# A top-2 mixture of experts: from all eight experts for every token to rows sorted by expert, in 92 slot tiles

## Chip, cores and metric

The kernel runs on one core of a Trainium2 chip. The metric is device time in microseconds (us) of one execution. TensorE is called PE here, VectorE DVE, ScalarE ACT, GpSimd POOL and SyncE SP, as in the profile.

## What is computed

The input is x, 4 sequences of 1024 rows with 256 columns, in float32. Four blocks follow each other, each added to x: a cross-attention with 16 heads over 77 keys (block 1), a quantised feed-forward block with 768 inner columns (block 2), a second cross-attention whose output is normalised (block 3), and a mixture of experts (block 4). The change touches block 4 and the code around it:

```python
gate_scores = softmax(einsum('bsd,ed->bse', x, Wg) + bg)        # 8 experts
topk_scores, topk_idx = top_k(gate_scores, 2)
expert_outputs = einsum('bsd,eod->bseo', x, W) + b              # all 8, 256x256 each
selected = take_along_axis(expert_outputs, topk_idx)
output = sum(selected * topk_scores)                            # two of the eight count
x = x + output                                                  # x was layer-normalised on the way in
```

## The kernel before

The 4096 rows are 32 tiles of 128 rows (P = 128, NT = 32), and x stays in SBUF (`xs`) throughout. Each engine has a hand-written program; between the engines only semaphores order the work. Products of float32 precision are made of float32r products: both operands are split into a high part and the remainder (low), and three products are added (high x high, low x high, high x low). With a contraction over 256 = KT x 128 that is six matmuls for one product. ACT makes the high part by a copy that casts, DVE the low part by a subtraction.

**Stages.** `finish` (line 214) runs the end of block 2 (`down`), block 3 (`attention1`, line 1205) and block 4 (`moe`, line 2431) in one block of code, and interleaves their steps by hand: `steps(a, n)` advances the attention by n steps on that engine, `steps(m, n)` the experts. Block 3 makes one tile in one step t, from t = -5 to 33, as a software pipeline. On PE a step is: transposes of the probabilities (`probs_T`, L1316), scores of tile t + 2 in four groups of six matmuls with 320 columns (L1297), transposes of the normalised rows of tile t + 3 (L1346), and the product with the folded values, 30 matmuls with 256 columns (L1367). ACT casts the transposed probabilities (L1380), takes 16 exponentials with a sum for each tile (L1390) and copies the results (L1418, L1423). DVE takes maxima (L1521), remainders, sums and the statistics of two layer norms (L1574, L1566, L1586, L1593). POOL scales the probabilities (L1468), takes the power -1/2 (L1461) and adds the normalised output to x (L1479, L1481). The three score banks S, the bank X, three banks R and the bank Y fill all eight banks of PSUM.

**Weights of block 4.** `MoeWeights` (line 1616) loads the eight 256x256 matrices over SP (L1643), and PE transposes them in the steps t = 24 to 30 of block 3 (`mw.transpose`); ACT and DVE make `m_wh` and `m_wl`. The gate's weights lie behind them in `m_wh`, split as well.

**Experts.** `moe` handles one tile per step. DVE normalises the row tile (L2715, L2721), PE transposes it (L2543), ACT and DVE split it (L2593, L2704), PE makes the gate's logits (L2519, four small matmuls) and then all eight experts: `experts(t, q)` is six matmuls with 512 columns, two experts at once, for q = 0 to 3 (`product`, L2495). A softmax and a top-2 on 8 columns (L2655 to L2697) give a gate `g` with six zeros. DVE adds four experts, weighted, to x (L2643), ACT weights the other four (L2571), POOL adds these up (L2611, L2614), and one matmul brings the weighted biases (L2556). Tiles 4 to 27 run in a hardware loop of two tiles. SP writes the output two tiles at a time (L2630). Block 4 starts as soon as PE is through with block 3, and the last tile's output ends the program.

**Queues.** Every engine's instructions run in order, DMA issues included: an engine that waits to issue a DMA dispatches nothing behind it. In this part all DMAs are issued from SP. POOL issues none.

Of the kernel before, what the change touches and what calls it, by code (L numbers as in the profile page):

```python
# [11 lines left out]
U8 = mybir.dt.uint8  # L12
ACT = mybir.ActivationFunctionType
# [3 lines left out]
P = 128  # L17
# [18 lines left out]
NE = 8  # L36

# [104 lines left out]
def _program(nc, stack, x, ctx_kv, mask, w, out):  # L142
# [16 lines left out]
    def col(a, t, n=1):  # L159
# [5 lines left out]
    s_vw, s_go = stack.enter_context(nc.semaphore("vw")), stack.enter_context(nc.semaphore("gout"))  # L165
    nneg = sbuf(stack, "nneg", [P, B])
# [16 lines left out]
    mw = MoeWeights(nc, sem, fold, w, ident)  # L183
    att = attention1(nc, sem, down, xt, dict(ident=ident, mhalf=mhalf, nneg=nneg, s_vw=s_vw, s_go=s_go, vscr=vscr,
                                             fold=fold, mw=mw))
    experts = moe(nc, sem, att, xs, xt, col, dict(w, ident=ident, mhalf=mhalf, mw=mw), out)
# [27 lines left out]
def finish(nc, down, att, experts):  # L214
# [3 lines left out]
    with nc.Block() as block:  # L218
# [7 lines left out]
        def _(pe):  # L226
# [17 lines left out]
        @block.scalar  # L244
        def _(act):
            d, a, m = down.scalar(act), att.scalar(act), experts.scalar(act)
            steps(d)
            steps(a, 5 + NT - 2)
            steps(m, 3)
            steps(a, 1)  # L250
            steps(m, 1)
            steps(a, 2)
            steps(m, 1)
            steps(a)
            steps(m)

        @block.gpsimd
        def _(pool):
            a, m = att.gpsimd(pool), experts.gpsimd(pool)
            steps(a, 5 + NT - 3)  # L260
            steps(m, 1)
            steps(a, 1)
            steps(m, 1)
            steps(a, 1)
            steps(m, 2)
            steps(a, 2)
            steps(m, 1)
# [4 lines left out]
        def _(dve):  # L272
# [10 lines left out]
            steps(a, NT - 4)  # L283
            steps(m, 1)
            steps(a, 1)
            steps(m, 1)
            steps(a, 1)
            steps(m, 1)
            steps(a, 1)
            steps(m, 1)  # L290
            steps(a, 1)
            steps(m, 1)
            steps(a, 1)
# [911 lines left out]
def attention1(nc, sem, down, xt, c):  # L1205
# [17 lines left out]
    s_vw, mw, fold = c["s_vw"], c["mw"], c["fold"]  # L1223
# [6 lines left out]
    with ExitStack() as st:  # L1230
        ps = [st.enter_context(nc.psum_tensor(f"a1_ps{i}", [P, 512], F32)) for i in range(8)]
        S, X, R, Y = ps[0:3], ps[3], ps[4:7], ps[7]
        fold.at, place = fold.work, fold.place
# [24 lines left out]
        rest = [(2 * NWT + i, S[i // 2][:, i % 2 * D:(i % 2 + 1) * D]) for i in range(2 * NE + 1 - 2 * NWT)]  # L1258

        def filled(n):  # L1260
            return min(n - n % 2 + 2, 2 * NE + 1)
# [8 lines left out]
        def sync(sp):  # L1270
# [4 lines left out]
            for b in range(1, B):  # L1275
# [1486 lines left out]
```

## Time and profile before

| | us |
|---|---|
| median of 3 runs (lowest, highest) | 1114.54 (1112.24, 1116.98) |
| the profiled execution: its time | 1115.72 |
| the profiled execution: its span, first to last instruction | 1114.0 |
| PE busy | 1045.0 (94% of the span) |
| DVE busy | 904.9 (81%) |
| ACT busy | 732.5 (66%) |
| POOL busy | 467.6 (42%) |
| data moved by DMA | 82.70 MB |

Busy time is the union of an engine's instructions in time; register, branch, semaphore and DMA-issuing instructions are not in it. A mean duration in a row is that of one instruction from start to end, and neighbours on PE overlap, so that the distance between two of them is shorter than the mean. "PEclk" is the granted clock of PE as a share of the full 2.4 GHz; its other level is 1.2 GHz. A DMA row tells the time from its issue to its landing; an issue row of a queue (SPq) tells how long the issuing instruction took.

### The profile page before, as it was taken

How to read it: one execution, taken by the hardware profiler on the slowest of the kernel's cores; microseconds unless marked ns; L12 is line 12 of the kernel's file. 1: busy time of each engine (PE TensorE's matmuls, PEld its weight loads, DVE VectorE, ACT ScalarE, POOL GpSimd, SP SyncE). 2: the span in 40 equal slices, each digit the busy share in tenths (PEclk: the TensorE clock that was granted, in tenths of full speed). 3: DMA queues.
4: the chain of work that ended last, by engine and by line, in shares of the span. 5: the costliest groups of instructions: out<-in, count | busy, mean ns of one | idle time of the engine just before them, and what ended most of it. 6: DMA issues, size and time to landing. Idle time of an engine off the chain costs nothing.

```text
span 1114.0 us, 21548 instructions
## 1 busy us (share of the span) xinstructions
PE 1045.0 (94%) x6538; PEld 887.5 (80%) x6538; DVE 904.9 (81%) x2506; ACT 732.5 (66%) x2360; POOL 467.6 (42%) x529
## 2 busy tenths in 40 slices
PE   7999999998799889778899999999999999999997
PEld 6877878878588667444799999999999878888876
DVE  6899998886776699987667678777887688888885
ACT  2667777673355889678977789888988633333333
POOL 2345454442000488544001356566655544333343
PEclk9999999997799999798799999999999999999999
DMA  9000000000224386699401411011100000000000
GB/s 286 4 1 2 1 1 2 1 2 1 90 113 184 135 281 249 207 356 347 124 1 53 124 51 37 13 49 48 49 1 2 1 9 22 19 19 19 19 19 29
DMA packets 49787, 82.70 MB, mean 74 GB/s; under 512 B 4359, under 2 KB 35423, under 8 KB 49695
## 3 DMA queue, kind: packets, MB, share of 16 engines
q1 hardware_dynamic: 48319, 80.78, 21.3%
q10 hardware_dynamic: 1376, 0.79, 0.3%
q8 instruction: 46, 0.75, 0.3%
q14 instruction: 46, 0.38, 0.1%
HBM read 45.66 MB, written 35.90 MB: 73 GB/s over the span
## 4 chain that ended last, share of the span: by engine, by line
PE 44%; DVE 4%; issue 1%; ACT 1%; POOL 1%; DMA 1%; DVEq 0%; POOLq 0%; ACTq 0%
PE m_ps L2495 13%; PE a_ps L1367 10%; PE a_ps L1297 10%; PE f_ps L2396 5%; PE a_ps L1316 3%; PE m_ps L2519 1%; DMA k_raw<-vw_scratch 1%; PE m_ps L2543 1%; PE a_ps L1346 1%; DVE m_xl L2704 1%; ACT a_U L1390 0%; PE m_ps L2531 0%; PE a_ps L1681 0%; DVE m_g L2691 0%; ACT VW_high L562 0%
## 5 line engine op out<-in xcount | busy, mean ns | idle before, releaser
L1390 ACT ACTIVATE a_U<-a_ps,a_mx 128x78 f32<-128x78 f32 x512 | 159.9, 381 | 4.1 <-DVE a_mx L1521 1.8
L1390 ACT ACTIVATION_READ_ACCUMULATOR a_U<-a_ps,a_mx 128x1 f32 x512 | 133.0, 261 | 0.0
L1521 DVE TENSOR_REDUCE a_mx<-a_ps 128x4 f32<-128x320 f32 x128 | 62.0, 485 | 39.5 <-PE a_ps L1297 39.4
L2578 ACT ACTIVATE m_ex<-m_ls 128x8 f32<-128x8 f32 x32 | 6.7, 209 | 128.9 <-DVE m_ls L2667 128.9
L2611 POOL TENSOR_TENSOR m_half<-m_half 128x512 f32<-128x512 f32 x32 | 41.0, 1282 | 117.2 <-ACT m_half L2571 117.2
L1468 POOL TENSOR_TENSOR a_U<-a_U,a_rc 128x1280 f32<-128x1280 f32 x32 | 74.6, 2332 | 26.6 <-DVE a_rc L1511 26.6
L2495 PE MATMUL m_ps<-m_wh,m_xh 128*128 128x512 f32 x256 | 85.6, 415 | 0.0
L1461 POOL TENSOR_TENSOR a_xrs<-a_xve,mhalf 128x1 f32<-128x1 f32 x32 | 19.7, 617 | 156.3 <-DVE a_xve L1593 156.3
L984 PEld LDWEIGHTS a_ps<-vals,a_PT 128*128 128x128 f32 x640 | 79.7, 199 | 2.2 <-issue 0.4
L2495 PE MATMUL m_ps<-m_wh,m_xl 128*128 128x512 f32 x256 | 80.0, 393 | 0.0
L2495 PE MATMUL m_ps<-m_wl,m_xh 128*128 128x512 f32 x256 | 79.7, 392 | 0.0
L984 PE MATMUL a_ps<-vals,a_PT 128*128 128x34 f32 (+1 forms) x640 | 77.4, 279 | 0.0
L1098 DVE TENSOR_SCALAR a_U<-a_ps 128x320 f32<-128x320 f32 x128 | 59.2, 483 | 21.7 <-PE a_ps L891 12.7
L2254 POOL TENSOR_SCALAR f_sg<-f_sg 128x1024 f32<-128x1024 f32 x24 | 29.4, 1225 | 100.5 <-ACT f_sg L2141 100.3
L2643 DVE SCALAR_TENSOR_TENSOR xs<-m_ps,m_g,xs 128x256 f32 (+1 forms) x128 | 61.2, 478 | 11.7 <-PE m_ps L2495 9.1
L1297 PE MATMUL a_ps<-k_high,a_xnT 128*128 128x320 f32 x256 | 66.6, 341 | 3.5 <-ACT a_U L1390 3.5
L1047 ACT ACTIVATE a_U<-a_U,a_mx 128x80 f32<-128x80 f32 x256 | 67.6, 346 | 0.0
L1380 ACT CAST a_PT<-a_ps 128x512 fp32r<-128x512 f32 (+1 forms) x96 | 46.1, 517 | 32.3 <-PE a_ps L1316 32.2
L1060 POOL TENSOR_TENSOR a_xrs<-a_xve,mhalf 128x1 f32<-128x1 f32 x32 | 21.4, 669 | 109.1 <-DVE a_xve L1174 109.1
L1043 ACT ACTIVATE a_U<-a_U 128x640 f32<-128x640 f32 x32 | 23.6, 737 | 64.9 <-POOL a_U L1068 64.9
L1068 POOL TENSOR_TENSOR a_U<-a_U,a_mx 128x320 f32<-128x320 f32 x64 | 45.7, 718 | 31.7 <-DVE a_mx L1103 31.7
L1297 PE MATMUL a_ps<-k_low,a_xnT 128*128 128x320 f32 x256 | 58.4, 309 | 0.0
(273 smaller groups left out, 3358.0 us busy)
## 6 DMA issues: line engine op xcount, KB each, us to landing
up_scratch<-f_ub SPq DMA_DIRECT2D x24, 512.0 KB, 3.2
f_ul<-up_scratch SPq DMA_DIRECT2D x24, 512.0 KB, 5.8
key_scratch<-p_keys SPq DMA_DIRECT2D x8, 640.0 KB, 6.7
k_raw<-key_scratch SPq DMA_DIRECT2D x8, 640.0 KB, 5.3
k_raw<-vw_scratch SPq DMA_DIRECT2D x4, 1280.0 KB, 5.9
vw_scratch<-p_vw SPq DMA_DIRECT2D x15, 320.0 KB, 6.0
h_scratch<-f_hh SPq DMA_DIRECT2D x8, 512.0 KB, 2.7
h_scratch<-f_hl SPq DMA_DIRECT2D x8, 512.0 KB, 3.1
```

The lines of the kernel that those rows point to most:

```text
L984: last = pe.matmul(PV[:, h0 * E0:(h0 + nh) * E0], PTs[t.p][:, j, :], pr.vals[:].rearrange("p b s e -> p (b s e)")[:, bass.ds(t.batch * (NS ...
L1047: last = act.activation(v, v, ACT.Exp, bias=mx[nxt.p][:, h:h + 1])
L1098: dve.tensor_scalar(U[a.p][:, g * QW:(g + 1) * QW], S[sb[g]][:, 0:QW], CLAMP, -CLAMP, ALU.min, ALU.max).then_inc(s_clip, 1)
L1297: last = pe.matmul(bank(a, g)[:, 0:QW], x_[a.p][:, k, :], k_[a.batch % 2][:, k, g * QW:(g + 1) * QW], start=(n == 0), stop=(n == 3 * KT - 1))
L1367: last = pe.matmul(Y[:, 0:D], p_[t.p][:, j, :], v_[:, j, :], start=(n == 0), stop=(n == 3 * NJ - 1))
L1380: act.copy(PTs[t.p][:, js[0]:js[-1] + 1, :].rearrange("p j n -> p (j n)"), R[k][:, 0:len(js) * P]).then_inc(s_PTe, 1)
L1390: last = act.activation(U[a.p][:, h * KP:h * KP + NKEY + 1], bank(a, g)[:, (h % 4) * KP:(h % 4) * KP + NKEY + 1], ACT.Exp, bias=mx[a.p][:, ...
L1468: pool.tensor_tensor(heads(U[a.p]), heads(U[a.p]), rc[a.p][:].unsqueeze(2).broadcast_to([P, H, KP]), ALU.mult).then_inc(s_N, 1)
L1521: dve.tensor_reduce(mx[a.p][:, 4 * g:4 * g + 4], bank(a, g)[:, 0:QW].rearrange("p (h k) -> p h k", k=KP), AX.X, ALU.max, negate=True).then ...
L2396: last = pe.matmul(Y[j][:, 0:D], lhs, w_[:, 2 * u + k, :], start=(u == 0 and o_ is oh and w_ is dTh and k == 0), stop=(u == UC - 1 and w_ ...
L2495: last = pe.matmul(o_, x_[a.p][:, k, :], w_[:, k, cols], start=(n == 0), stop=(n == 3 * KT - 1))
L2643: dve.scalar_tensor_tensor(xt(t), X[e // 2][:, (e % 2) * D:(e % 2 + 1) * D], g[t.p][:, e:e + 1], xt(t), ALU.mult, ALU.add).then_inc(s_acc, 1)
```

## The change

**Routing moves into block 3.** A new class `Routing` runs beside the attention, some steps behind it. For every tile: DVE's statistics and normalisation three to five steps after the tile (`choices`), a store of the normalised tile to DRAM (`store`, SP), two transposes on PE (`turn`), a copy on ACT (`copies`), two full-float32 matmuls with 8 columns for the logits (`logits`), and one addition on DVE. The tiles form four groups of 8, 10, 8 and 6. Once for each group: 28 small DVE operations in four consecutive steps (`top_two`, `slots`), most of which wait for the one before through a semaphore (`link`), two small exponentials on ACT, and 1 + n small matmuls on PE (`ranks`, prefix sums by a triangular matrix and by ones). They give each row's two positions in a list sorted by expert, in which each expert starts on a multiple of 128; a group of n tiles has 2n + 7 slot tiles, 23 + 27 + 23 + 19 = 92 in all.

**Rows travel through DRAM.** In step 3 ACT issues four DMAs that clear the 92 slot tiles (92 x 128 KiB). SP reloads each normalised tile from DRAM into one of four buffers, and POOL scatters it twice by indirect DMA, once for each chosen expert (`send`): 64 scatters of 128 rows with 1 KiB. The sends of tile t are set for step START + GROUPS + 11 + j, from step 19 on; POOL's last ones come after the attention.

**Experts.** `moe` is new: for each slot tile, two transposes, a split (ACT, DVE), and on PE a bias matmul and six matmuls with 256 columns, whose weights are addressed by a register that holds the slot's expert. PE reads the registers of a group (23, 27, 23, 19) from SBUF ahead of its first slot. ACT copies the result, SP stores it two slots at a time, and SP loads the slot tiles four at a time. POOL gathers the two result rows of every row by 64 more indirect DMAs (`fetch`), a group's only after all of its slots are stored, into a ring of 6 buffers; DVE adds them to x with the gate as scale (`combine`, two operations for each tile), and SP writes out one tile at a time. All of it is written out, with no loop.

```diff
+GROUPS = (8, 10, 8, 6)
+SLOTS = [2 * n + NE - 1 for n in GROUPS]
+NBACK = 6
 # finish, tensor
-            steps(a, NT - 2)
-            steps(m, 3)
-            steps(a, 1)
-            steps(m, 2)
-            steps(a, 1)
+            steps(a, NT + 1)
             steps(m, 1)
             steps(a)
             steps(m)
 # attention1: tensor
+                if g == 2:
+                    rt.spare_read(pe, a.t0 - 3)
+                if g == 3:
+                    rt.logits(pe, a.t0 - 2)
...
+                rt.turn(pe, t.t0)
 # attention1: scalar
+                    probs(t, 0)
+                    probs(t, 1)
+                rt.copies(act, t.t0)
+                if t.ok():
+                    probs(t, 2)
 # attention1: gpsimd, vector
+                rt.moves(pool, t)
+                rt.choices(dve, t)
+class Routing:
+    def clear_slots(self, act):
+        act.wait_ge(self.s_zero, 1)
+        for g in range(NG):
+            act.dma_start(self.xd[g].rearrange("(i p) d -> p i d", p=P),
+                          self.zero[:].unsqueeze(1).broadcast_to([P, SLOTS[g], D])).then_inc(self.s_zero, 16)
+    def copies(self, act, t):
+        if t == 3:
+            self.clear_slots(act)
...
+    def send(self, pool, t):
+        g = GROUP[t]
+        pool.wait_ge(self.s_zero, 1 + 16 * NG)
+        pool.wait_ge(self.s_again[t % self.NR], 16 * (t // self.NR + 1))
+        pool.wait_ge(self.s_slot, 2 * g + 1)
+        for i in range(2):
+            pool.indirect_dma_start(
+                out=self.xd[g], out_offset=bass.IndirectOffsetOnAxis(ap=self.slot[:, i, t:t + 1], axis=0),
+                in_=self.xr[t % self.NR][:], in_offset=None).then_inc(self.s_sent[t % self.NR], 16)
+    def choices(self, dve, t):
+        if t >= 7:
+            dve.wait_ge(self.s_E, 4 * min(t + 3, NT))
...
 # moe: tensor
+                if i == FIRST_SLOT[g]:
+                    pe.wait_ge(rt.s_slot, 2 * g + 2)
+                    where[g] = nc.values_load_multi_w_load_instructions(
+                        rt.expert[0:1, i:i + SLOTS[g]], engines=[mybir.EngineType.PE], ...)[1]
+                e = bass.ds(where[g][i - FIRST_SLOT[g]], D)
+                pe.wait_ge(s_xl, i + 1)
...
+                pe.matmul(o_, rt.ones[0:32, :], mw.be[:, e], start=True, stop=False)
+                for x_, w_ in ((xh, mw.wh), (xl, mw.wh), (xh, mw.wl)):
+                    for k in range(KT):
+                        last = pe.matmul(o_, x_[i % NH][:, k, :], w_[:, k, e], start=False, stop=(n == 3 * KT - 1))
+            for i in range(NST):
+                product(i)
+                if i + AHEAD < NST:
+                    turn(i + AHEAD)
+                rt.logits(pe, STEP0 + i)
+                rt.turn(pe, STEP0 + i)
 # moe: vector, COMBINE: tile 0 at slot 31, 8 at slot 59, 18 at slot 81, then one every 2 slots
+            def combine(t):
+                dve.wait_ge(s_back[t % NBACK], 32 * (t // NBACK + 1))
+                dve.scalar_tensor_tensor(x_, back[t % NBACK][:, 0, :], rt.gate[:, 0, t:t + 1], x_, ALU.mult, ALU.add)
+                dve.scalar_tensor_tensor(x_, back[t % NBACK][:, 1, :], rt.gate[:, 1, t:t + 1], x_, ALU.mult, ALU.add)
+            for i in range(NST):
+                low(i + 2)
+                rt.choices(dve, STEP0 + i)
+                if i in COMBINE:
+                    combine(COMBINE[i])
 # moe: gpsimd
+            for t in range(STEP0, STEP0 + 3):
+                rt.moves(pool, t)
+            for t in range(tail + 2, START[3]):
+                rt.send(pool, t)
+            for t in range(START[1]):
+                fetch(t)
+            for t in range(START[3], NT):
+                rt.send(pool, t)
+            for t in range(START[1], NT):
+                fetch(t)
```

## Rows read from the trace of the kernel before

**Rows 1.** Busy time of each engine (instructions) by stretch, then granted clock, DMA share, GB/s:
```profile
core 0: us, PE busy (x) PEld busy (x) DVE busy (x) ACT busy (x) POOL busy (x), PEclk, DMA share, GB/s
2.00:20.00 18.00, 14.53 (x79) 11.49 (x78) 12.46 (x54) 3.48 (x8) 4.27 (x16) 0.91 1.00 302
650.00:800.00 150.00, 149.84 (x1155) 147.05 (x1154) 121.37 (x334) 134.03 (x672) 95.52 (x87) 1.00 0.16 46
886.00:914.00 28.00, 25.99 (x161) 22.75 (x162) 23.30 (x96) 7.29 (x25) 11.67 (x17) 1.00 0.00 1
914.00:1100.00 186.00, 184.46 (x899) 148.75 (x898) 163.43 (x702) 63.35 (x227) 73.11 (x86) 1.00 0.06 20
```

**Rows 2.** The chain that ended last, in order of time: start, length, what
```profile
652.91 3.56 PE a_ps L1367 x30
...
661.45 3.55 PE a_ps L1367 x30
...
886.32 3.86 PE a_ps L1367 x30
...
1086.47 2.77 PE m_ps L2495 x12
```

**Rows 3.** The same chain, short pieces around both stages:
```profile
624.33 0.22 PE a_ps L1346 x2
...
890.18 0.34 PE m_ps L2519 x4
...
1075.21 0.05 issue
...
1082.80 0.12 PE m_ps L2556
```

**Rows 4.** The page's costliest groups: busy us, mean ns of one, idle before:
```profile
L2611 POOL TENSOR_TENSOR m_half<-m_half 128x512 f32<-128x512 f32 x32 | 41.0, 1282 | 117.2 <-ACT m_half L2571 117.2
L1468 POOL TENSOR_TENSOR a_U<-a_U,a_rc 128x1280 f32<-128x1280 f32 x32 | 74.6, 2332 | 26.6 <-DVE a_rc L1511 26.6
...
L984 PE MATMUL a_ps<-vals,a_PT 128*128 128x34 f32 (+1 forms) x640 | 77.4, 279 | 0.0
...
L2643 DVE SCALAR_TENSOR_TENSOR xs<-m_ps,m_g,xs 128x256 f32 (+1 forms) x128 | 61.2, 478 | 11.7 <-PE m_ps L2495 9.1
```

**Rows 5.** Groups of ACT and DVE instructions in block 3, same columns:
```profile
L1423 ACT CAST a_xnT<-a_ps 128x256 fp32r<-128x256 f32 x11 | 4.4, 404 | 0.0
L1418 ACT COPY a_yb<-a_ps 128x256 f32<-128x256 f32 x11 | 4.2, 382 | 0.0
...
L1574 DVE BATCH_NORM_STATS2 a_stats<-xs 128x6 f32<-128x256 f32 x10 | 4.1, 406 | 0.0
L1566 DVE TENSOR_SCALAR a_xn<-xs,a_xag,a_xrs 128x256 f32<-128x256 f32 x10 | 4.0, 401 | 0.0
...
L1511 DVE RECIPROCAL a_rc<-a_den 128x16 f32<-128x16 f32 x11 | 2.8, 253 | 0.4
...
L1586 DVE BATCH_NORM_AGGREGATE a_xag<-a_stats 128x2 f32<-128x6 f32 x10 | 1.5, 149 | 0.0
```

**Rows 6.** The DMA-issuing instructions of SP's queue, the program's first 21 us:
```profile
0.82 0.43 SPq L870 DMA_DIRECT2D ctx<-in_ctx  x1
...
6.95 5.18 SPq L1723 DMA_DIRECT2D f_raw<-in_L_ffn_w_down  x1
12.17 8.28 SPq L867 DMA_DIRECT2D xs<-in_x  x3
```

**Rows 7.** DMA issues by tensor: count, KB each, median us from issue to landing
```profile
k_raw<-key_scratch SPq DMA_DIRECT2D x8, 640.0 KB, 5.3
...
out<-xs SPq DMA_DIRECT2D x16, 256.0 KB, 2.1
```

**Rows 8.** One DVE line at two times in block 4, in order of time:
```profile
1004.98 1.01 DVE L2721 TENSOR_SCALAR m_xn<-xs,m_ag,m_rstd 128x256 f32 x1
...
1012.14 0.41 DVE L2721 TENSOR_SCALAR m_xn<-xs,m_ag,m_rstd 128x256 f32 x1 [0.15 <-DVE m_stats L2715]
```

More of the change, by code:

```diff
@@ L36 @@
 NE = 8
+GROUPS = (8, 10, 8, 6)
+NG = len(GROUPS)
+START = [sum(GROUPS[:g]) for g in range(NG)]
+GROUP = [g for g in range(NG) for _ in range(GROUPS[g])]
+SLOTS = [2 * n + NE - 1 for n in GROUPS]
+FIRST_SLOT = [sum(SLOTS[:g]) for g in range(NG)]
+NST = sum(SLOTS)
+NBACK = 6
 def tile_heads(j):
@@ L165, in _program @@
     s_vw, s_go = stack.enter_context(nc.semaphore("vw")), stack.enter_context(nc.semaphore("gout"))
+    s_sent = [stack.enter_context(nc.semaphore(f"sent{i}")) for i in range(Routing.NR)]
+    s_back = [stack.enter_context(nc.semaphore(f"back{i}")) for i in range(NBACK)]
     nneg = sbuf(stack, "nneg", [P, B])
@@ L282, in _ @@
             steps(d)
[L283 to L293, printed above, removed]
+            steps(a, NT)
             steps(m, 1)
@@ L1354, in body @@
                     scores(nxt, 3)
+                elif t.t0 >= 0:
+                    rt.logits(pe, t.t0)
                 if t.ok():
@@ new lines, in scalar, with high, result @@
+        def scalar(act):
+            def high(i):
+                if i >= NST:
+                    return
+                act.wait_ge(s_T, i + 1)
+                if i >= NH:
+                    act.wait_ge(s_E, i - NH + 1)
+                act.copy(xh[i % NH][:].rearrange("p k n -> p (k n)"), T[i % len(T)]).then_inc(s_xh, 1)
+            def result(i):
+                u, j = UNIT_OF[i]
+                act.wait_ge(s_E, i + 1)
+                if j == 0 and u >= NY:
+                    act.wait_ge(s_stored[u % NY], 16 * (u // NY))
+                act.copy(ys[u % NY][:, j, :], Y[i % len(Y)]).then_inc(s_y, 1)
+            high(0)
+            high(1)
+            yield
+            for i in range(NST):
+                high(i + 2)
+                result(i)
+                rt.copies(act, STEP0 + i)
+                yield
@@ new lines, in gpsimd, with fetch @@
+        def gpsimd(pool):
+            def fetch(t):
+                g = GROUP[t]
+                if t == START[g]:
+                    last = UNIT_OF[FIRST_SLOT[g] + SLOTS[g] - 1][0]
+                    for b in range(NY):
+                        pool.wait_ge(s_stored[b], 16 * ((last - b) // NY + 1))
+                if t >= NBACK:
+                    pool.wait_ge(s_done, 2 * (t - NBACK + 1))
+                for i in range(2):
+                    pool.indirect_dma_start(
+                        out=back[t % NBACK][:, i, :], out_offset=None, in_=yd[g],
+                        in_offset=bass.IndirectOffsetOnAxis(ap=rt.slot[:, i, t:t + 1], axis=0)
+                    ).then_inc(s_back[t % NBACK], 16)
+            for t in range(STEP0, STEP0 + 3):
[8 more added lines that the diff above has]
+                fetch(t)
+            yield
```

826 lines of the change are left out of this document (485 added, 341 removed).

## The prediction

> **What bounds the kernel now.** I read the stretches first. In the attention (650 to 800 us) PE is busy 149.8 of 150 us, ACT 134.0, DVE 121.4, POOL 95.5; in the expert stage (914 to 1100) PE 184.5 of 186 us and DVE 163.4 [rows 1]. Both stages are bound by PE at the full granted clock. The chain agrees: it goes from product to product on PE. Two neighbouring attention products start 661.45 - 652.91 = 8.54 us apart, the last one ends at 886.32 + 3.86 = 890.2 us, and twelve expert matmuls with 512 columns take 2.77 us, 0.231 each [rows 2]. So the chain holds 890 us up to the end of the attention and 224 us after it. DMA is nearly idle in the expert stage, a share of 0.06, which 20 GB/s fill [rows 1].
>
> **The attention after the change.** PE gets per tile two transposes, 0.22 us as L1346's pair [rows 3], and two full-float32 matmuls, 2 x 77.4 / 640 = 0.24 us by L984, which has 34 columns instead of 8 [rows 4]. Over some 26 steps that is 12 us. With 1 + n small matmuls for each of the first groups, 0.34 / 4 = 0.09 us each as the logits of L2519 [rows 3], some 3 us, it makes **15 us**, all on the path, as PE has no idle time to give.
>
> DVE gets per tile statistics 0.41, normalisation 0.40, aggregation, epsilon and the logit addition 3 x 0.15, together 1.26 us [rows 5]. It has 121.4 / 17.6 = 6.9 us of work in a step of 8.54 [rows 1, 2], so 8.2 in a step that PE makes 9.0. That fits. The group's 28 small operations don't: at 0.25 us, as L1511 [rows 5], and 0.05 for the semaphore between them [rows 3], they are 8.4 us in four steps, 2.1 a step, which makes 10.3 against 9.0. Ten such steps lie in the attention: 13 us at most, none if the operations fall into holes. I take **8**. The added wait of `choices` (for the exponentials of tile t + 2) stands ahead of the next step's first maximum; `sums` of the next step waited for the same exponentials before, so it costs nothing while DVE has its slack, and is inside the 8 where it has none. ACT's new copy is 0.40 [rows 5] on 134.0 / 17.6 = 7.6 us, within 9.0: nothing, as long as PE bounds. POOL has 5.4 us of a step and gets 0.6.
>
> **The clearing DMAs** are the term that I look at hardest. In step 3 ACT issues 92 x 128 KiB = 11.5 MiB in 1 KiB pieces. An issue normally takes 0.43 us, but with transfers queued it takes as long as the data: three loads of 1 MiB took 8.28 us to issue, 2.76 each, and one of 768 KiB 5.18 [rows 6]. The first MiBs passed quickly (about 2 were in flight when the issues became slow). So ACT is held for (11.5 - 2) x 2.76 = 26 us; by the 302 GB/s of that stretch [rows 1] it is 33. ACT's exponentials are behind the issue, and PE, DVE and POOL need them within a step, so the whole pipeline stops. ACT's slack of about 1 us a step gives next to nothing back. Bounds: 2 us (four normal issues) and 33. Nearest is the same instruction under load: **28 us**. What SP loads at the time is needed some steps later.
>
> So the attention ends at 890 + 15 + 8 + 28 = **941 us**.
>
> **The experts on PE.** A 256-column matmul costs 3.56 / 30 = 0.119 us [rows 2], no more per column than with 512, and the bias one is like L2556's 0.12 [rows 3]. A slot is 7 x 0.119 + 0.22 = 1.05 us, 92 slots 97 us. Against this stand 32 tiles of 186 / 28 = 6.6 us. Full tiles would be 64; the padding makes 28 of the 92.
>
> The register loads are 92 reads from SBUF by PE's own sequencer, ahead of the group that waits for them, so PE is idle in them. No row has one. From below a semaphore's hop, 0.05 us [rows 3], from above an issue by SP, 0.43 [rows 6]: 5 to 40 us. It is nearer to the short step of a sequencer than to an instruction that writes descriptors; I take 0.15, **14 us**. The Trainium skill, Runtime: NRT & Kernel Launch, section Instruction fetch mechanics, has about 200 ns for each register; by it the term would be 18 us. No row shows it. Addressing by register inside the matmuls is set at nothing: L2643, whose x is addressed by a register in the loop and not outside, has one mean of 478 ns [rows 4]. Above, 0.2 us a slot, 18 us.
>
> ACT's two copies are 0.79 us a slot and DVE's split and half a tile's addition 0.41 + 0.48 = 0.89 [rows 4, 5]: both under 1.05. In the first nine slots DVE also has five tiles' routing and the rest of two groups' chores, about 14 us on top of 4, in the time of 9.5: **8 us** of PE waiting. The start costs 2. PE ends at 941 + 97 + 14 + 8 + 2 = 1062.
>
> **The tail.** After the last slot: copy 0.4, store landing 2.1 to 5.3 [rows 7], twelve gathers for group 4 one behind the other on POOL, landing 2.1 to 5.3, two additions 0.96 [rows 4], output 2.1 [rows 7]. With the gather's price below that is 0.4 + 2.5 + 14.4 + 2.5 + 1 + 2.1 = 23: 1085.
>
> **POOL and DMA beside it.** No row has an indirect DMA. Below, SP's issue at 0.43 us [rows 6]; above, POOL's longest pass, 2.33 [rows 4]. It has to read and use 128 addresses one by one, so it is nearer to POOL's pass over 128x512, 1.28 [rows 4], than to SP's issue of a regular pattern; I take **1.2 us**. The 26 sends by step 32 add 2.4 us to POOL's 6.0 in each step: 8.4 of 9.0, hidden. After the attention there remain 38 scatters and 64 gathers: 102 x 1.2 = 122 us, 941 + 7 (until the drain steps are over) + 122 + 8 (landing, addition, output) = 1078. DMA has to move in that time 92 slot loads, 92 result stores, 36 scatters, 64 gathers, 18 reloads and 32 outputs, 334 x 128 KiB = 43.8 MB: 145 us at 302 GB/s [rows 1], 115 at the 380 of the 2.76 us per MiB [rows 6], against some 145 us. So three resources are nearly equally loaded and wait for each other in turns (DVE's `combine` is ahead of the next split, SP's reloads are ahead of stores); I add 2 us.
>
> The sum is 1087 us of span. The profiled execution took 1.7 us more than its span (1115.72, 1.2 above the median of 1114.54), so **1088 us**: 2.4% less. The expert stage gains 224 - 146 = 78 us, and the attention gives back 51.
>
> **Rivals.** (A) The clearing doesn't hold ACT, if a queue takes long store-only DMAs in full: for it, only four issues; against it, the rows with three. Then 28 - 1 us less: **1060**. (B) **POOL becomes the bound, slower than before.** The same DVE operation took 1.01 us and 0.41 us within a few steps, the long one while POOL worked [rows 8]: the two hold each other up at SBUF. If an indirect DMA costs 1.8 us, the chain is 941 + 7 + 184 + 8 = 1140, and sends in the attention (3.6 + 6.0 against 9.0) add 9: **1150**. It decides from (1113 - 956) / 102 = 1.54 us on. The Trainium skill, SBUF — State Buffer, section Who interferes with whom, says that a VectorE instruction in a two-port mode locks out the descriptor writing of GpSimd's DMAs; the normalisations of block 4 are of this kind. By it the rival has its mechanism, and the trace agrees that the two collide, not on the size. (C) PE's registers bound: 0.43 us a load and 0.2 in each slot are 26 + 18 us more, **1132**; nothing in the trace speaks for it but that nothing prices it. (D) The DVE chores and the clearing cost nothing and a gather takes 0.6 us: 1040, the low side. (E) That the change doesn't do what it says would leave eight experts' matmuls in place; the diff removes them all, and I give it nothing.
>
> **Chances.** About 0.5% (6 us) is what a measurement of this kernel can tell from no change. Forecast 0.52 (own range 1068 to 1112), A 0.14, B 0.20, C 0.12, D 0.02. Faster by over 0.5% means below 1109: nearly all of the forecast's case, A and D: 0.48 + 0.14 + 0.02 = 0.64. Same (1109 to 1120): 0.08, from the upper edge of the forecast and the lower of B and C. Slower: 0.28. The range takes in A's better half and B's lower half: 1052 to 1142.
>
> **What would show each step.** Right: a hole of 26 to 33 us on ACT and PE near 655 us (624 + 3 x 8.54 and a bit), with an ACTq issue of that length; attention products 9.0 us apart after step 7 and up to 10.3 in the group steps; slots 1.05 us apart with idle PE of 3 to 4 us ahead of slots 23, 50, 73; gathers 1.2 us apart on POOL; a last store some 23 us after the last matmul. Wrong: DVE's `combine` waiting for gathers for more than 10 us in all (B), PE idle between the matmuls of one slot (C), no hole on ACT (A). If the clock falls below 1.00 in the hole or between slots, the matmuls behind cost up to twice their time; the sum has nothing for that.

## The result, and the profile after

The changed kernel takes 1173.5 us (median of four runs, 1169.5 to 1176.2) against 1115.8 us before (1112.2 to 1119.8; a fourth run has joined the three of the table above): a ratio of 1.0514, 95% interval 1.0465 to 1.0563. It is slower by 5%, where I had forecast 2.4% less. The profiled execution has a span of 1172.4 us.

The stretches of the changed kernel, with the columns of [rows 1] (time, then busy us of PE, PEld, DVE, ACT and POOL, granted clock, DMA share, GB/s):
```profile
650.00:800.00 150.00, 124.87 (x947) 121.85 (x944) 106.52 (x319) 104.96 (x516) 79.08 (x82) 0.92 0.37 118
850.00:960.00 110.00, 102.65 (x781) 99.68 (x780) 98.82 (x279) 76.70 (x373) 79.25 (x83) 0.97 0.17 56
965.00:1005.00 40.00, 36.06 (x136) 29.05 (x136) 20.08 (x83) 8.70 (x29) 19.98 (x23) 0.51 0.49 150
1020.00:1035.00 15.00, 8.45 (x42) 6.84 (x43) 2.12 (x5) 2.89 (x9) 9.63 (x10) 0.73 0.76 236
1040.00:1060.00 20.00, 20.00 (x128) 15.88 (x127) 10.23 (x25) 9.07 (x28) 14.55 (x15) 1.00 0.92 285
```
PE is idle for 25 of 150 us in the first stretch, where it was idle for 0.2 [rows 1], and for 7 of 110 in the second. The third is the seam between attention and experts: PE is busy, but the granted clock is 0.51, which is the lower of TensorE's two levels (1.2 GHz instead of 2.4). The fourth holds a group boundary. In the last everything runs at full clock, with DMA busy 0.92 of the time, where it was 0.06 before.

ACT and its queue in step 3 (start, length, what, and the idle time before it):
```profile
650.53 0.59 ACT L1386 CAST a_PT<-a_ps 128x512 fp32r<-128x512 f32 x1 [0.42 <-PE a_ps L1317]
650.92 0.38 ACTq L1823 DMA_DIRECT2D slot_scratch<-r_zero  x1
...
651.34 23.69 ACTq L1823 DMA_DIRECT2D slot_scratch<-r_zero  x3
675.07 0.37 ACT L1386 CAST a_PT<-a_ps 128x256 fp32r<-128x256 f32 x1 [23.47 <-issue]
```
The hole is there: the first clearing transfer was issued in 0.38 us, the other three held the queue for 23.7, and ACT's next copy came 23.5 us late.

A slot at full clock, and the start of the next, on PE (a record covers x matmuls, their modelled ends overlap, so the starts are what to read):
```profile
1045.99 0.38 PE L2893 MATMUL m_ps<-ident,m_xin 128*128 128x128 f32 x2
1046.30 0.38 PE L2912 MATMUL m_ps<-m_be,r_ones 32*128 x1
1046.61 0.50 PE L2916 MATMUL m_ps<-m_wh,m_xh 128*128 x2
1046.95 0.40 PE L2916 MATMUL m_ps<-m_wh,m_xl 128*128 x2
1047.18 0.40 PE L2916 MATMUL m_ps<-m_wl,m_xh 128*128 x2
1047.42 0.38 PE L2893 MATMUL m_ps<-ident,m_xin 128*128 128x128 f32 x2
```
From one pair of transposes to the next it is 1.43 us; I had forecast 1.05. The last two pairs of products lie 0.23 and 0.24 us apart, as forecast. The 0.38 us too much stand around the bias product (L2912): 0.31 from the transposes to it, 0.31 from it to the first pair and 0.34 for that pair are 0.96 us, where the forecast has 0.22 + 0.12 + 0.24 = 0.58. The busy share doesn't show it: PE counts as busy for all 20 us of the last stretch above.

What the registers cost, by the same trace:
```profile
L2901 PEldq TENSOR_LOAD <-r_expert x4: 2508/5808/8649, 964.2 to 1112.1; - x4
...
L2916 PEldq ALU_OP  x276: 32/32/36, 967.0 to 1147.1; - x138
...
L2912 PEldq FUSED_REGOPS  x92: 37/37/37, 966.8 to 1146.6; - x92
```
The columns are shortest, median and longest in ns. The four loads, of 23, 27, 23 and 19 registers at once, took 2.5, 8.6, 5.9 and 5.7 us, 0.25 us on average for each of the 92; PE stood idle 2.3, 6.6, 3.8 and 3.7 us by them, 16 us in all. (The expectation of e1_static below has 2.9 and 2.7 for the last two, and 14 for the sum; the trace has 3.83 and 3.66.) The Trainium skill, Runtime: NRT & Kernel Launch, section Instruction fetch mechanics, has about 200 ns for a register; the average is a quarter above it, and the groups lie between 0.11 us a register (the first) and 0.32 (the second).

One step of attention with a send, DVE and POOL:
```profile
856.08 0.96 POOL L1916 DMA_INDIRECT slot_scratch<-r_xr,r_slot  x1 [0.30 <-issue]
...
856.85 2.73 DVE L1575 TENSOR_SCALAR a_xn<-xs,a_xag,a_xrs 128x256 f32<-128x256 f32 x1
...
857.06 2.35 POOL L1476 TENSOR_TENSOR a_U<-a_U,a_rc 128x1280 f32<-128x1280 f32 x1
```
POOL's long product, which starts behind the send, falls onto DVE's normalisation, which takes 2.73 us where it took 0.40 [rows 5]. The six steps from 847 to 900 us had 1.76 to 2.91 us so, the steps before the first send 0.40.

### The profile page after: what moved, and what is told of

It is laid out like the page before. It is cut to its first block and busy times, and to the rows that moved or that the text cites. A ratio compares the mean times of both kernels' runs of the same rounds, so it can differ in the third digit from the quotient of the medians.

```text
span 1172.4 us, 21331 instructions
## 1 busy us (share of the span) xinstructions
PE 1032.8 (88%) x6570; PEld 878.1 (75%) x6570; DVE 860.0 (73%) x2133; ACT 732.9 (63%) x2328; POOL 532.7 (45%) x594
## 5 line engine op out<-in xcount | busy, mean ns | idle before, releaser
L1396 ACT ACTIVATION_READ_ACCUMULATOR a_U<-a_ps,a_mx 128x1 f32 x512 | 130.2, 255 | 0.0
L2945 ACT COPY m_ys<-m_ps 128x256 f32<-128x256 f32 x92 | 34.3, 373 | 123.2 <-PE m_ps L2916 122.4
L2962 DVE TENSOR_TENSOR m_xl<-m_ps,m_xh 128x256 fp32r<-128x256 f32 x92 | 39.0, 424 | 92.4 <-ACT m_xh L2938 91.6
L1469 POOL TENSOR_TENSOR a_xrs<-a_xve,mhalf 128x1 f32<-128x1 f32 x32 | 22.8, 713 | 180.6 <-DVE a_xve L1602 180.6
L1916 POOL DMA_INDIRECT slot_scratch<-r_xr,r_slot x64 | 63.8, 996 | 54.0 <-issue 52.8
L2998 POOL DMA_INDIRECT m_back<-back_scratch,r_slot x64 | 60.9, 951 | 47.2 <-DMA back_scratch<-m_ys 21.9
L1047 POOL TENSOR_TENSOR a_xrs<-a_xve,mhalf 128x1 f32<-128x1 f32 x32 | 21.5, 671 | 109.2 <-DVE a_xve L1161 109.2
L1539 DVE TENSOR_TENSOR a_PTl<-a_ps,a_PT 128x512 fp32r<-128x512 f32 (+1 forms) x96 | 54.1, 592 | 22.3 <-ACT a_PT L1386 22.3
L1298 PEld LDWEIGHTS a_ps<-k_high,a_xnT 128*128 128x128 f32 x256 | 40.2, 193 | 27.6 <-ACT a_U L1396 25.7
```

What stands on the lines that cost most here:

```text
L1298: last = pe.matmul(bank(a, g)[:, 0:QW], x_[a.p][:, k, :], k_[a.batch % 2][:, k, g * QW:(g + 1) * QW], start=(n == 0), stop=(n == 3 * KT - 1))
L1396: last = act.activation(U[a.p][:, h * KP:h * KP + NKEY + 1], bank(a, g)[:, (h % 4) * KP:(h % 4) * KP + NKEY + 1], ACT.Exp, bias=mx[a.p][:, ...
L1539: dve.tensor_tensor(PTl[t.p][:, js[0]:js[-1] + 1, :].rearrange("p j n -> p (j n)"), R[k][:, 0:len(js) * P], PTs[t.p][:, js[0]:js[-1] + 1, ...
L1916: pool.indirect_dma_start(out=self.xd[g], out_offset=bass.IndirectOffsetOnAxis(ap=self.slot[:, i, t:t + 1], axis=0), in_=self.xr[t % self. ...
L2998: pool.indirect_dma_start(out=back[t % NBACK][:, i, :], out_offset=None, in_=yd[g], in_offset=bass.IndirectOffsetOnAxis(ap=rt.slot[:, i, t ...
```

## The experiments

The times are medians; the ratio is to the kernel before, measured beside it on the same chip, with its 95% interval. Between kernels that were measured at different times I compare the ratios. 0.001 of the ratio is 1.1 us.

**1. Is it the registers?** The expert of slot i is i mod 8 at a fixed address, without any load, which leaves the choice of the expert out; the second kernel keeps the loads in its source.
```diff
-    e = bass.ds(where[g][i - FIRST_SLOT[g]], D)
+    e = slice(i % NE * D, (i % NE + 1) * D)
```


> Against the changed kernel (1173.5 us). Edit: slot i multiplies by expert i mod 8 at a fixed address, and nothing is loaded into registers, so what is left out is the choice of the expert. Theory 1 (TensorE pays for the registers in the expert stage): the slot pitch at full clock falls from 1.44 to about 1.06 us (92 x 0.38 = 35 us), the four idle stretches at the group boundaries (2.3 + 6.5 + 2.9 + 2.7 = 14 us) go, and the time falls by 49 us to about 1124 us; if the stretches at half clock go with them, by up to 75 us, to 1098 us. Rival (the indirect DMAs on POOL or the DMA traffic set the end of the stage): TensorE gets ahead and waits for rows or for the gathers, and the time stays within 10 us of 1173 us.

> Edit: the registers are loaded as in the changed kernel, but slot i multiplies by expert i mod 8 at a fixed address (the choice of the expert is left out). If the address arithmetic of five register instructions a slot is the larger part, this takes 92 x 0.38 = 35 us off, to about 1138 us, with the four idle stretches of 14 us at the group boundaries still there; if the loads and the half clock behind them are the larger part, it takes less than 15 us off, to 1160 us or more. The difference to the kernel without loads prices the loads.

Measured: 1157.1 us, ratio 1.0356 (1.0312 to 1.0400), and 1148.0 us, 1.0258 (1.0184 to 1.0333). The second trace has no TENSOR_LOAD: nothing read the registers any more, so the two are the same program on PE, they don't tell loads and addressing apart, and the 9 us between them are the spread of that program. What decides is the slot, of e1_static on PE:
```profile
1084.31 0.38 PE L2893 MATMUL m_ps<-ident,m_xin 128*128 128x128 f32 x2
1084.62 0.38 PE L2908 MATMUL m_ps<-m_be,r_ones 32*128 32x256 f32 x1
1084.93 0.50 PE L2912 MATMUL m_ps<-m_wh,m_xh 128*128 128x256 f32 x2
1085.27 0.40 PE L2912 MATMUL m_ps<-m_wh,m_xl 128*128 128x256 f32 x2
1085.51 0.40 PE L2912 MATMUL m_ps<-m_wl,m_xh 128*128 128x256 f32 x2
1085.74 0.38 PE L2893 MATMUL m_ps<-ident,m_xin 128*128 128x128 f32 x2
```
The same starts to 0.01 us, 1.43 us a slot, without one register. My theory of 35 us of address arithmetic was wrong: it costs nothing that the pitch shows, as the prediction had it. Only the stops at the boundaries are the registers'.

**2. The clearing off ACT.** 24 pieces of four tiles, issued by SP, one a step.
```diff
-        if t == 3:
-            self.clear_slots(act)
...
+                rt.clear_slots(sp, t)
                 rt.store(sp, t)
```


> Edit: the slot rows are cleared by the sync engine in 24 pieces of four tiles, one a step, and no longer by four transfers of ScalarE in step 3. Theory: ScalarE's 23.7 us hole is on the path of attention, so attention ends 24 us earlier (936 instead of 960.7 us) and the time falls by 24 us to about 1150 us. Rival 1: the same 11.5 MiB spread over the steps delays the stores and reloads behind them, and under 10 us are gained (over 1163 us). Rival 2: the later stages are bound by POOL, and what attention gains is waited for later.

Measured: 1140.2 us, 1.0211 (1.0172 to 1.0250): 33 us less, more than the hole of 24. In the profiled executions it is 30 us: attention ended 25 us earlier, which is the hole and the half clock behind it (0.50 from 675 to 680 us, 0.78 to 685), and the starts of the 92 slots spread over 4 us less, as the seam's stretch at half clock was shorter by some slots. What makes the medians differ by 3 us more isn't shown.

**3. DVE's normalisations in another form**, with the deviation as a broadcast second tensor.
```diff
-    dve.tensor_scalar(xn[b.p][:], xt(b), xag[:, b.p, 0:1], xrs[:, b.p:b.p + 1],
-                      ALU.subtract, ALU.mult)
+    dve.scalar_tensor_tensor(xn[b.p][:], xt(b), xag[:, b.p, 0:1],
+                             xrs[:, b.p:b.p + 1].broadcast_to([P, D]), ALU.subtract, ALU.mult)
```


> Edit: the three normalisations of VectorE are written with the reciprocal deviation as a broadcast second tensor instead of a second scalar. Theory (the 1.0 us sends push POOL's long product into the normalisation, which takes 2.6 to 2.9 instead of 0.40 us where they meet): the long ones go, the steps with sends lose 1 to 2 us each, and the time falls by 5 to 15 us, to 1158 to 1168 us. Rival: the instruction takes 0.4 to 0.6 us longer in every step and the stretched one was beside other work, and the time is the same or up to 10 us more.

Measured: 1171.0 us, 1.0505 (1.0428 to 1.0581), the same as the changed kernel. The long ones didn't go:
```profile
L1575 DVE SCALAR_TENSOR_TENSOR a_xn<-xs,a_xag,a_xrs x32: 474/476/3046, 598.5 to 925.7; 128x256 f32<-128x256 f32 x32
```
The short ones cost 0.07 us more and the longest 3.05 instead of 2.91. The form was no cure, and what the collision costs stays unmeasured. By the Trainium skill, SBUF — State Buffer, section Who interferes with whom, a VectorE instruction with two SBUF inputs also contends with a GpSimd instruction that reads SBUF; the trace agrees, in its 3.05 us.

**4. One register a slot**, loaded two slots ahead, on top of the kernel of experiment 2.
```diff
+            def locate(i):
...
+                where[i] = nc.values_load(rt.expert[0:1, i:i + 1], engines=[mybir.EngineType.PE], ...
...
             for i in range(NST):
+                locate(i + 2)
                 product(i)
```


> Edit, on top of the kernel that clears from the sync engine (1140.2 us): one register is loaded a slot, two slots ahead, in place of 19 to 27 at once at each group's start. Theory (the loads stop TensorE at the group boundaries, and its clock falls behind each stop): the idle stretches there (2.3 + 6.5 + 3 + 3 = 14 us or so) go, and with them the 5 slots at half clock behind each of the last three (15 x 1.07 = 16 us), so the time falls by 20 to 30 us, to 1110 to 1120 us. Rival (a load alone costs TensorE 0.4 us or more wherever it stands): 92 x 0.4 = 37 us come back in the slots, whose pitch rises from 1.44 to 1.8 us, and the time is 1140 to 1150 us.

Measured: 1126.3 us, 1.0072 (1.0048 to 1.0097): 15 us under e3_clear_sp by the ratio, less than the 20 to 30 expected. The pitch stayed at 1.44; the idle stretches at the boundaries are gone, and slots 23, 50 and 73 start 1.4 us after their neighbours. Slot 32 now starts 4.9 us after slot 31, a stop that experiment 7 takes up.

**5. Filling PE at the seam.** First 40 transposes ahead of the first slot, then 12 in each of the first nine slots (on the kernel of experiment 6).
```diff
+            keep_busy(pe, ps[4], ident, 40)
...
+                if len(T) <= i < len(T) + 9:
+                    keep_busy(pe, T[i % len(T)], ident, 12)
```


> Edit, on top of e5_spread: 40 transposes of the identity (4.6 us at full clock) stand on TensorE between the first three turns of slot rows and the first slot's product, where it otherwise waits. Theory (what lowers the clock for the first 27 to 40 us of the expert stage is TensorE's idle time at the seam): the first slots run at full clock, their pitch of 2.5 to 6.4 us halves, and the time falls by 10 to 15 us against e5_spread. Rival (the clock falls for another reason, the load of the seam or of the whole chip): the clock stays at 0.50 there and the fill costs up to 5 us.

> Edit, on top of e7_bias128: 12 transposes more (1.3 us at full clock) in each of the first nine slots. Theory (the clock falls there since TensorE is idle for a third of a step while VectorE and ScalarE route the last tiles): with the fill it keeps 1.00, a step takes 3.0 to 3.3 us instead of 3.8, and the time falls by 3 to 8 us. Rival (idle time there is not what lowers it): the clock stays at 0.50, each step takes 2.6 us more at half clock, and the time rises by about 23 us.

Measured: e6_fill 1130.9 us, 1.0108 (1.0051 to 1.0164), no gain on e5_spread. The clock was still 1.00 in the fill and fell to 0.50 some 7 us behind it, in the second slot, after PE had been idle again (1.55 us for DVE, 0.55 for ACT). e11_stepfill 1115.2 us, 0.9984 (0.9955 to 1.0014). The seam of e11_stepfill:
```profile
940.00:965.00 25.00, 24.23 (x213) 23.63 (x211) 16.09 (x69) 7.51 (x23) 16.65 (x19) 1.00 0.64 211
965.00:995.00 30.00, 28.88 (x211) 25.33 (x210) 10.47 (x28) 13.39 (x41) 17.54 (x19) 1.00 0.79 256
```
The clock is 1.00 through the stretch that had 0.51, with 24.23 of 25 us busy; slots 3 to 5 start 2.8 to 3.1 us apart instead of 3.5 to 3.8, 1.3 of it fill. So PE's idle time inside the first slots, where DVE and ACT route the last tiles, lowers the clock, and it comes back only 24 to 41 us later in the kernels without the fill. The gain in time is small, 3 us by the ratio against e7_bias128, and the two intervals overlap.

**6. The bias product.** On 128 rows, 96 of them zero, instead of 32; then left out.
```diff
-        self.be = nc.alloc_sbuf_tensor_at("m_be", [32, EW], ...
+        self.be = nc.alloc_sbuf_tensor_at("m_be", [P, EW], ...
...
-                pe.matmul(o_, rt.ones[0:32, :], mw.be[:, e], start=True, stop=False)
+                pe.matmul(o_, rt.ones[:], mw.be[:, e], start=True, stop=False)
```


> Edit, on top of e5_spread: the bias product takes 128 rows (96 of them zero) in place of 32. In the changed kernel a slot takes 1.44 us where 7 matmuls at 0.119 and two transposes at 0.11 make 1.05; the bias product's start lies 0.31 us behind the transposes' and the next one 0.31 us behind it, where every other matmul takes 0.12. Theory (a weight load of 32 rows among loads of 128 costs TensorE its overlap): the pitch falls to 1.1 to 1.2 us and the time by up to 22 us. Rival (the overlap is lost at the waits for semaphores and the new accumulation, whatever the rows): the pitch stays at 1.40 to 1.44 us.

> Edit, on top of e5_spread: the bias product is left out (so the expert's bias is missing from the output), and the first of the six products starts the sum. Theory of the 32 rows: the pitch falls from 1.44 to 1.06 to 1.12 us (32 us in 92 slots). Rival (lost at the waits): it falls by the 0.12 us of one matmul only, to 1.32 us (11 us).

> Edit: the changed kernel itself with the bias product on 128 rows, nothing else. Theory: the slot pitch at full clock falls from 1.44 to 1.05 to 1.25 us, and the time by 10 to 25 us from 1173.5 us. Rival (the waits for VectorE, ScalarE and the transfers take its place): under 8 us, as e7_bias128 gave 7.0 us against e5_spread.

> Edit: e7_bias128 with the registers loaded 19 to 27 at once again, so e3_clear_sp with the bias product on 128 rows. Theory (single loads cost TensorE some 0.15 us a slot, which the long bias product had hidden): the pitch between the group boundaries is 1.05 to 1.08 us, the 30 us of e16_bias_only come off here too, and the time is 1108 to 1113 us, 6 to 11 us under e7_bias128. Rival (the loads in blocks cost 14 us and half clock behind them, as they did before): 1130 us or more.

Measured: e7_bias128 1119.3 us, 1.0013 (0.9985 to 1.0042); e8_nobias 1111.4, 0.9951 (0.9921 to 0.9981), 13.5 us under e5_spread by the ratio and not 32, with slots 1.29 us apart in the median and 0.93 where nothing holds them up; e16_bias_only 1143.0, 1.0226 (1.0189 to 1.0263), 30.5 us or 0.029 of the ratio under the changed kernel by this line alone; e17_block 1119.8, 1.0033 (1.0009 to 1.0058), 20 us under e3_clear_sp. A slot of e16_bias_only:
```profile
1099.94 0.38 PE L2893 MATMUL m_ps<-ident,m_xin 128*128 128x128 f32 x2
1100.08 0.37 PE L2912 MATMUL m_ps<-m_be,r_ones 128*128 x1
1100.29 0.40 PE L2916 MATMUL m_ps<-m_wh,m_xh 128*128 x2
1100.53 0.40 PE L2916 MATMUL m_ps<-m_wh,m_xl 128*128 x2
1100.77 0.41 PE L2916 MATMUL m_ps<-m_wl,m_xh 128*128 x2
1101.01 0.38 PE L2893 MATMUL m_ps<-ident,m_xin 128*128 128x128 f32 x2
```
With four times the rows the slot takes 1.07 us here and 1.05 on others: the forecast's sum, to the hundredth. A bias product with 32 rows among matmuls with 128 cost 0.38 us.

Fewer rows alone don't do it. The bias product of the kernel before, L2556, has 96 rows among matmuls with 128 (its trace again; here the record covers one matmul, its neighbours two, 0.23 us apart):
```profile
1082.18 0.62 PE L2495 MATMUL m_ps<-m_wl,m_xh 128*128 128x512 f32 x2
1082.63 0.28 PE L2556 MATMUL m_ps<-m_be,m_gT 96*128 96x256 f32 x1
1082.75 0.63 PE L2495 MATMUL m_ps<-m_wh,m_xh 128*128 128x512 f32 x2
```
It starts 0.22 us after the matmul before it and is over in 0.12, without a gap on either side. So 32 rows cost 0.38 us and 96 nothing; where the line lies between them, and why, no run shows. The Trainium skill, TensorE: Matmul & The Clock Gate, section Step-by-step: what each phase is for, says that weight loads are pulled ahead of running matmuls where the row groups don't conflict or the load goes to the background weight buffer, and that the number of rows doesn't matter to a load's time. The trace agrees with the second for the load alone (0.18 us with 32 rows, 0.19 with 128) and not for what stands around it. A lost pull-ahead would fit the gaps, but isn't shown, and L2556 loses nothing.

e7_bias128 gained only 7 us on e5_spread, with a median pitch of 1.34 us. I put that down to the single loads (0.31 us each on PE's queue), and e17_block, with the blocks again, was to get it back. It has a median pitch of 1.06 us, so the theory was right there, but slots 23, 50 and 73 start 7.7 to 9.7 us after their neighbours again, and the 91 pitches sum to 150.5 us against 151.3. The time is the same, and both forecasts of it missed. In these two kernels the forms of the loads cost the same; experiment 7 has a pair in which they don't.

**7. The late gathers, and everything together.** Combinations start at slots 38, 66 and 88 instead of 31, 59 and 81, reloads are asked for one a slot, the last ones at slot 44 (e9_sched); that with the fill of e11_stepfill (e13_both, starts at 38, 63 and 83); that with groups of 9, 10, 8 and 5 tiles (e15_groups, starts at 40, 65 and 85); that with loads in blocks (e18_block_all). e12_logits and e14_both_low take the router's logits in the reduced form, on e7_bias128 and e13_both, and leave their precision out.
```diff
-    for g, step in ((0, 31), (1, 59), (2, 81)):
+    for g, step in ((0, 38), (1, 66), (2, 88)):
...
-    AGAIN = {2 * j: (tail + j,) for j in range(START[3] - tail)}
+    AGAIN = {j: (tail + j,) for j in range(START[3] - tail)}
...
-        self.rgT = place("r_rgT", [P, KT, NE])
+        self.rgT = place("r_rgT", [P, KT, NE], F32R)
...
-GROUPS = (8, 10, 8, 6)
+GROUPS = (9, 10, 8, 5)
```


> Edit, on top of e7_bias128 (1119.3 us): the combination of a group's tiles starts seven slots later (slots 38, 66 and 88 in place of 31, 59 and 81), and the reloads of the rows still to be sent are asked for one a slot in place of one every two, the last two at slot 44. In e7_bias128 VectorE stood at slot 32 and at slot 62 for gathers that POOL had not issued (TensorE idle 6 and 3 us, and half clock for some 3 slots behind each). Theory: these 9 us, and the 5 us at half clock, go, and the time falls to 1105 to 1112 us. Rival (POOL's chain of indirect DMAs of 1.25 us each sets the end by itself): TensorE ends earlier, POOL does not, and the time stays at 1117 to 1121 us.

> Edit, on top of e7_bias128: the router's logits are taken in the reduced form that the other products use, in place of the full one (their precision is what is left out). Theory (the four records of 8 columns a tile that I had put at 0.24 and that take 0.6 us are half of what a step of attention grew by): a step falls from 9.2 to 8.9 us, attention ends 8 to 12 us earlier, and the time falls by as much. Rival (the chores on VectorE and POOL set the step): under 3 us.

> Edit: e9_sched and e11_stepfill together (combinations from slots 38, 63 and 83, 12 transposes more in each of the first nine slots), on e7_bias128. Theory (the late gathers and the seam's half clock are separate costs): 6.7 us (e9_sched against e7_bias128) and 4.1 us (e11_stepfill against it) add up, to 1106 to 1110 us, 0.7 to 1.0% under the kernel before. Rival (what TensorE gains at the seam is waited for at POOL's chain of gathers): not under 1112 us.

> Edit: e13_both with the router's logits in the reduced form (their precision is left out). Theory (full-precision logits cost TensorE 0.2 to 0.3 us a tile in attention and as much at the seam): 8 to 10 us under e13_both. Rival (the transfers, at 0.9 of their capacity in the expert stage, set the pace by now): under 3 us.

> Edit: e13_both with groups of 9, 10, 8 and 5 tiles in place of 8, 10, 8 and 6 (combinations from slots 40, 65 and 85). Theory (behind the last product stand two gathers of 1.25 us for each tile of the last group): the tail of 24 us falls by 2.5 us, and the time by as much. Rival (the gathers of the group before now end after the last product, or the later start of the first group costs more): no gain, or 2 us more.

> Edit: e15_groups with the registers loaded in blocks. Theory of the single loads: 6 to 10 us under e15_groups (1107.9 us), at 1098 to 1102 us. Rival (in e15_groups the transfers and POOL set the pace, not the single loads): within 3 us of it, or above by the stops at the three boundaries.

Measured:
```
e9_sched       1112.5 us  0.9951 (0.9922 to 0.9981)
e12_logits     1109.0 us  0.9944 (0.9915 to 0.9974)
e13_both       1112.5 us  0.9959 (0.9929 to 0.9989)
e14_both_low   1108.4 us  0.9912 (0.9883 to 0.9942)
e15_groups     1107.9 us  0.9898 (0.9856 to 0.9939)
e18_block_all  1115.3 us  0.9992 (0.9967 to 1.0017)
```
e9_sched took away the stop at slot 32, where DVE's combination waited for a gather and PE for DVE (slot 32 started 7.3 us after slot 31 in e7_bias128), and is 0.5% faster than the kernel before. It has another stop in its place: slot 52 starts 4.9 us after slot 51, where ACT waited 6.4 us for the landing of a store of results and PE for what ACT feeds. e13_both and e15_groups have it too (3.2 and 4.8 us). With the fill on top nothing is added: the time is the one of e13_both's rival, though its cause, POOL's chain of gathers, isn't shown by that. The full-precision logits cost 5 to 8 us by the ratios; from its first product to its last, attention took 7.1 us less without them in e12_logits against e7_bias128, and 4.1 in e14_both_low against e13_both. e15_groups is the best version that leaves nothing out, 1.0% under the kernel before; against e13_both the intervals overlap, so that the groups' sizes gave the 4.6 us is likely and not shown. e18_block_all missed its forecast of 1098 to 1102 us: with the loads in blocks the same kernel is 7.4 us slower (10 by the ratios, whose intervals don't overlap), so that here single loads are the better form. Its slots are 1.06 us apart in the median, against 1.32, and wait at the boundaries again.

**8. The transfers.** Why did nothing add up? e15_groups with half of the slot rows loaded (the other slots' products are left out).
```diff
-                sp.dma_start(xin[n % NXIN][:, 0:size, :], rt.xd[g][k * P:(k + size) * P, :] ...
+                part = (size + 1) // 2
+                sp.dma_start(xin[n % NXIN][:, 0:part, :], rt.xd[g][k * P:(k + part) * P, :] ...
```


> Edit: e15_groups with only the first half of each chunk of slot tiles loaded (the other slots work on older rows, so their products are what is left out). About 46 of 92 tiles of 128 KB, 6 MB of some 43 MB that the expert stage moves, are no longer moved; the engines' instructions stay. Theory (the 16 transfer engines, 0.8 to 0.98 busy at 265 to 307 GB/s through the expert stage of e15_groups, are its bound): 6 MB at 300 GB/s are 20 us, of which the seam and the tail don't give back their share, so 6 to 15 us under e15_groups (1107.9 us). Rival (POOL's chain of gathers, at 1.25 us each, is the bound, whatever the bytes): within 3 us of it.

Measured: 1101.9 us, 0.9853 (0.9826 to 0.9880). That is 6 us less by the medians and 5 by the ratios, at the lower edge of the theory, and the two intervals overlap. The same stretches of e15_groups and then of e19_half_load:
```profile
1000.00:1020.00 20.00, 18.67 (x135) 16.12 (x134) 9.21 (x23) 9.56 (x30) 13.05 (x15) 1.00 0.92 302
```
```profile
1000.00:1020.00 20.00, 19.57 (x145) 17.41 (x144) 10.48 (x27) 10.36 (x32) 14.07 (x15) 1.00 0.76 234
```
With 0.76 instead of 0.92 of the transfer engines busy, PE did 10 matmuls more in these 20 us, and over the whole stage the last product ended 5.0 us earlier (1081.4 instead of 1086.4 us). An earlier kernel comes as high: e17_block shows shares of 1.01 and 1.02 at 340 GB/s from 1000 to 1020 and from 1040 to 1060 us, in its runs of slots at 1.05 us. So the transfers are likely one bound of the mended versions; how they share it with POOL's chain is open.

## Why the prediction was wrong

The expert stage and its tail were to take 146 us after attention and took 212; attention was to end at 941 us and ended at 960.7. By the prediction's own steps (the pitches of all 91 pairs of slots are read from the starts of the bias products):

- **The slot, 1.05 us.** This is the step that failed, and the term inside it is "the bias one is like L2556's 0.12". That row is a matmul with 96 rows. The bias product has 32, and brought the slot to 1.43 us: 0.38 x 92 = 35 us at full clock, 30.5 us by e16_bias_only. The rest of the slot's sum was right to 0.02 us.
- **The clock.** "The sum has nothing for that" was the second failure. 41 us at the seam ran at 0.50, and some three to six slots behind each boundary at 2.51 us instead of 1.44. Counted by pitches, 91 of them sum to 181.0 us; at 1.44 they would be 131. Of the 50 us between, 14 are the three later stops for loads, and the other 36 are half clock with the last tiles' routing in it, where I had put 8 for DVE. e11_stepfill showed where it comes from: PE's idle time within the first slots.
- **The clearing, 28 us.** The mechanism was right and the hole was 24 us. Taking it away gave 33 us by the medians and 30 in the profiled executions, 25 of them in attention.
- **Attention's own terms, 15 + 8 us,** were short by 24. Some 5 of these are a misreading: the chain's 890.2 us is not where attention ended before. Its last tile came behind the first experts' matmuls, and ended at 898.3 us:
```profile
892.04 1.25 PE L1316 MATMUL a_ps<-ident,a_U 128*128 128x128 f32 x10
...
896.91 1.36 PE L1367 MATMUL a_ps<-VW_high,a_PTl 128*128 128x256 f32 x10
```
  These transposes and the product behind them are 1.0 + 3.6 = 4.6 us of PE, which the changed kernel does ahead of its experts and the sum leaves out. The other 19 are the steps. The plain step grew from 8.53 to 9.2 us. The logits, put at 0.24 us a tile by L984, took 0.61 by their record (x4, so each of the two matmuls in two passes), which cost 5 to 8 us over the kernel against the reduced form; the group steps ran up to 13.8 us, with PE waiting 10.7 us in all ahead of the logits for ACT's exponentials. Which of the chores and the collisions of POOL and DVE makes these steps long wasn't separated; e4_norm could not.
- **The register loads, 14 us:** 16 us of idle PE. **Addressing, nothing:** nothing. So rival C, with 0.2 us a slot, was wrong by e1_static; slots were slower than the sum as it says, and the cause was another.
- **Indirect DMAs, 1.2 us:** the next one started 1.25 us later where nothing else held it up, 0.95 to 1.07 busy. Rival B's threshold of 1.54 us wasn't reached, and B was not what happened, though the kernel became slower as B has it: DVE's `combine` waited for gathers 14.0 us in all, more than the 10 that were to be B's sign, but only behind the last product. B's collision is real (0.40 to 2.9 us), in attention; among the gathers `combine` took 0.47 to 0.49 us each time.
- **The tail, 23 us:** 23.2, from the end of the last product to 1172.4, with twelve gathers in the order and at the pace forecast:
```profile
1148.78 0.40 PE L2916 MATMUL m_ps<-m_wl,m_xh 128*128 x2
...
1152.56 0.94 POOL L2998 DMA_INDIRECT m_back<-back_scratch,r_slot  x1 [11.27 <-DMA back_scratch<-m_ys]
1153.81 0.95 POOL L2998 DMA_INDIRECT m_back<-back_scratch,r_slot  x1 [0.30 <-issue]
...
1166.36 0.95 POOL L2998 DMA_INDIRECT m_back<-back_scratch,r_slot  x1 [0.30 <-issue]
...
1169.75 0.48 DVE L2972 SCALAR_TENSOR_TENSOR xs<-m_back,r_gate,xs 128x256 f32<-128x256 f32 x1
```
- **Three resources nearly equally loaded, 2 us.** PE was so late that this didn't show. In the mended versions it may have: single gains of 6.9 and 3.2 us (e9_sched and e11_stepfill on e7_bias128, by the ratios) came to 6.0 together, with two of the three starts of e13_both set otherwise than in e9_sched.

The missing 85 us are 20 in attention (24 less the 4 that the clearing was put too high) and 67 in the expert stage (35 bias, 28 clock and routing beyond the 8, 2 loads, 2 the start), less the 2 for resources that wait in turns. The chance for the forecast was too high, as its range rested on the prices of the new operations, and none of its bounds held the clock, which the text named as a danger without a price.

## What to carry to other kernels

A small product tacked on to a stream of large ones is not priced by its own length: look at the starts of its neighbours, and compare its shape with the shape of the row that its price comes from. Here 32 rows among 128 cost 0.38 us each, and padding them to 128 took it back. A change that trades matmuls for many short dependent steps puts holes into PE, and a hole can be paid twice, once as idle time and once as half clock behind it; put a price on that wherever a stage starts with PE waiting for others. When several mended costs stop adding up, look at the share of the engine that nobody watched, here DMA, from 0.06 to over 0.9.

## What I had not expected of the hardware

- A matmul whose weights have 32 rows among ones with 128 cost 0.38 us more than the same with 128 rows (slot 1.43 against 1.05 us, same instructions), while one with 96 rows among ones with 128 cost no more than its 0.12 us.
- Once the clock had fallen at the seam, it stayed at 0.50 for 41 us in the changed kernel and for 24 to 38 us in others without the fill, with PE busy 4.3 to 5.0 of each 5 us from 970 to 1005 us, while at the three later group boundaries, with one stop of 3.7 to 6.6 us each, it was there for 10 to 14.
- Loading registers one at a time (0.31 us each) or 19 to 27 at once (2.5 to 8.6 us) came to the same in one pair of kernels, 1119.3 and 1119.8 us, and not in another, 1107.9 and 1115.3.
- Three transfers of 2.4 to 3.4 MiB, behind one of 2.9, held the issuing queue for 23.7 us (340 GB/s moved from 675 to 680 us).
